# A transformer block in 64x64 products: `attend` and `combine` split over row halves, four PSUM pairs, small key weights, more warm-up

## The chip, the cores and the metric

One Trainium2 chip, all 8 cores, each with the same program on its own eighth of the columns. The time is device microseconds of the slowest core; the time before is the median of two runs.

## The reference

x is [1, 64, 96, 64] in float32: 64 rows s, 96 columns i, 64 channels. First attention along s, in each column by itself, with 8 heads of 32 channels and a sigmoid gate; then a mixture of 8 experts on every token, of which a softmax over the best two is taken.

```python
x = x + conv(_ln_c(x), ...)          # a LayerNorm again inside
t = tokens(x);  t = t + ffn(_ln_t(t), ...)

# conv: q, k, v = x @ Wq, x @ Wk, x @ Wv;  gate = sigmoid(x @ Wg + bg)
a = einsum('bsihc,btihc->bihst', q, k) / sqrt(32)
a = softmax(a + 1e9 * (mask - 1))
o = einsum('bihst,btihc->bsihc', a, v)
return (gate * o) @ Wo + bo

# ffn: E = 8 experts, 64 -> 256 -> 64, top 2
top_w, top_i = top_k(xf @ Wg + bg, 2);  w = one_hot(top_i) . softmax(top_w)
for e in range(8):
    h = gelu(xf @ W1[e] + b1[e])
    out = out + w[:, e:e+1] * (h @ W2[e] + b2[e])
```

## The kernel before

A core has 12 columns of 64 tokens, laid as 6 tiles p of 128 tokens (a column in each half of the rows) and 3 groups g of two tiles. All is float32, so TensorE passes each matmul twice: the profile counts two instructions, and as many weight loads, per `matmul` of the code.

Five engines each have one list, written out by hand, and wait for each other by semaphores: `block.sync` (SP, transfers), `block.gpsimd`, `block.scalar`, `block.vector`, `block.tensor`. The order of the calls at the end of each list is the order of the work; nothing reorders it. PSUM is eight banks. Three pairs of banks (0 to 5) go round by the table `TURNS` (L63): each entry is an operation, its number, and its pair, and `take_turn` (L709) makes TensorE wait until the readers of the last entry on the same pair have read. Banks 6 and 7 stand outside: `attend` and `out_project` share columns of bank 6 (`AO_BANK`), and `combine` goes to 6 or 7 by `Y_BANKS` (L73).

Attention. The keys aren't formed: Wk and Wq are multiplied once into key weights for each head (`key_weights`, L703, on a block-diagonal Wq that the host lays out, 160 KB for each of two transfers on ScalarE's queue), and `fill_keys` (L729) applies them to the normalised tokens z. `scores` (L766) writes a tile of 8 heads x 64 keys on 128 rows. VectorE adds the mask (`add_bias`, L471) and takes the maximum (L480), GpSimd subtracts it (`subtract_max`, L264), ScalarE takes the exponential, VectorE the sums and inverses, GpSimd normalises (L269). TensorE transposes the probabilities (`prob_transpose`, L777), ScalarE copies them (`probT_evac`, L340), and `attend` (L788) multiplies them with the values: two heads lie above each other on the 128 rows, and the values have zeros beside them, so that 128 rows contract into 64 output rows, a 128x64 tile. `apply_gate` (VectorE), `out_project` (L803, 128x64 tiles), `residual` (L499) and the second LayerNorm follow; its last step, `second_normalised` (L251), is GpSimd's.

Feed-forward. After `x2_transpose` (L812) and the copy `z2_evac` (VectorE) come 12 units u, four pairs of experts for each group: `hidden` (L833) fills a pair with 64x64 tiles, ScalarE takes the GELU in four pieces of 128x256 (L353), `combine` (L847) contracts 128 hidden rows into 64 channels for each expert, in 128x64 tiles, and `accumulate` (L562, VectorE) adds the results, weighted, expert 0 of the pair to x and expert 1 to `second_sum`. `add_sums` joins them and releases the store of the group. The routing weights are worked out on VectorE (`choose`) meanwhile; `weights_transpose` and `out_bias` add the experts' biases by a product.

Tile shape: an output of 64 rows takes half of the array's columns, a contraction over 64 rows half of its rows. So two 128x64 tiles or four 64x64 tiles can be at work at a time. Row halves write to different banks of a pair.

## Time and profile before

| | |
|---|---|
| median of two runs | 66.36 us (66.26 to 66.46) |
| the profiled execution, its own time | 65.69 us |
| its span, slowest core (core 4) | 63.8 us (cores 61.6 to 63.8) |
| TensorE busy | 52.5 us, 1260 matmuls |
| VectorE, ScalarE, GpSimd busy | 40.1, 39.2, 24.4 us |
| granted TensorE clock, mean of each core | 0.992 to 1.000 |

The span runs from the first to the last instruction on one core; the time holds in addition what lies around it. PE is TensorE's matmuls, PEld its weight loads, DVE VectorE, ACT ScalarE, POOL GpSimd; ACTq and SPq are DMA issues of these engines. A group or timeline row names the code line, the operation, the output and inputs, and the number of instructions (x16); 128*64 is the tile in the array, rows by columns, behind it the shape of the output. In square brackets or behind the last bar stands the idle time of the engine just before, with who ended it; "issue" is idle time in which the engine waited for nothing that the profile shows. A matmul's length holds its way through the array, so pace is read from start to start. In a windows row, busy time and count stand in the order PE, PEld, DVE, ACT, POOL, then the clock, the DMA engines' busy share and GB/s. The instruction queue q8 carries instruction code, 16 KB to a packet; its last figure is the share of 16 DMA engines' time in the window.

### The profile page before, as it was taken

How to read it: one execution, taken by the hardware profiler on the slowest of the kernel's cores; microseconds unless marked ns; L12 is line 12 of the kernel's file. 1: busy time of each engine (PE TensorE's matmuls, PEld its weight loads, DVE VectorE, ACT ScalarE, POOL GpSimd, SP SyncE). 2: the span in 40 equal slices, each digit the busy share in tenths (PEclk: the TensorE clock that was granted, in tenths of full speed). 3: DMA queues.
4: the chain of work that ended last, by engine and by line, in shares of the span. 5: the costliest groups of instructions: out<-in, count | busy, mean ns of one | idle time of the engine just before them, and what ended most of it. 6: DMA issues, size and time to landing. Idle time of an engine off the chain costs nothing.

```text
span 63.8 us, 2973 instructions; the slowest of 8 cores (61.6 to 63.8 us)
## 1 busy us (share of the span) xinstructions
PE 52.5 (82%) x1260; PEld 40.4 (63%) x1260; DVE 40.1 (63%) x169; ACT 39.2 (62%) x91; POOL 24.4 (38%) x39
## 2 busy tenths in 40 slices
PE   3825959996939997777797999999999999999900
PEld 2210437754616686655686979887899988797800
DVE  2966442289999998387660299703889149429560
ACT  0612232868694999798069919399932899793000
POOL 5718806006678999589539200000750000000000
PEclk9999999999999999999999999999999999999999
DMA  0767607989510000000000000000001000010001
GB/s 0 189 166 154 166 16 221 355 164 118 139 1 0 0 10 5 0 10 0 0 15 0 10 0 0 10 0 0 10 0 41 10 0 0 10 39 7 10 0 41
DMA packets 2261, 3.06 MB, mean 48 GB/s; under 512 B 840, under 2 KB 1864, under 8 KB 2120
## 3 DMA queue, kind: packets, MB, share of 16 engines
q1 hardware_dynamic: 1816, 2.42, 16.4%
q10 hardware_dynamic: 432, 0.46, 2.8%
q8 instruction: 10, 0.16, 1.2%
q14 instruction: 3, 0.02, 0.1%
HBM read 2.68 MB, written 0.20 MB: 45 GB/s over the span
## 4 chain that ended last, share of the span: by engine, by line
PE 71%; ACT 9%; DMA 7%; issue 5%; DVE 3%; ACTq 1%; DVEq 0%
PE ps L862 19%; PE ps L843 17%; DMA wqk_in<-in_wqk 7%; PE ps L738 6%; PE ps L799 5%; PE ps L784 5%; PE ps L774 4%; PE ps L752 3%; ACT keys L319 3%; ACT prob L338 3%; PE ps L818 2%; ACT probT L343 2%; PE ps L706 2%; PE ps L725 2%; PE ps L809 2%
## 5 line engine op out<-in xcount | busy, mean ns | idle before, releaser
L353 ACT ACTIVATE hid<-ps,const 128x256 f32<-128x256 f32 x48 | 18.2, 502 | 3.9 <-PE ps L843 3.9
L862 PE MATMUL ps<-w_sb,hid 128*64 128x64 f32 x384 | 12.9, 223 | 0.2
L862 PEld LDWEIGHTS ps<-w_sb,hid 128*64 128x64 f32 x384 | 12.0, 138 | 0.6 <-issue 0.5
L843 PE MATMUL ps<-z,w_sb 64*64 64x256 f32 x192 | 11.9, 380 | 0.0
L843 PEld LDWEIGHTS ps<-z,w_sb 64*64 64x64 f32 x192 | 7.7, 133 | 1.4 <-ACT hid L353 0.2
L267 POOL TENSOR_TENSOR score<-score,row_max 128x512 f32<-128x512 f32 x6 | 6.2, 1045 | 4.4 <-DVE row_max L482 4.4
L574 DVE SCALAR_TENSOR_TENSOR x_all<-ps,wexp,x_all 128x64 f32<-128x64 f32 x24 | 5.7, 279 | 3.1 <-PE ps L862 2.9
L272 POOL TENSOR_TENSOR prob<-prob,row_inv 128x512 f32<-128x512 f32 x6 | 6.3, 1044 | 2.0 <-DVE row_inv L490 2.0
L343 ACT ACTIVATE probT<-ps 128x512 f32<-128x512 f32 x6 | 3.6, 606 | 3.3 <-PE ps L784 3.2
L774 PE MATMUL ps<-keys,z_both 64*64 64x256 f32 x48 | 4.3, 430 | 1.6 <-ACT keys L319 1.6
L799 PE MATMUL ps<-probT,vals 128*64 128x64 f32 x96 | 4.3, 228 | 1.2 <-ACT probT L343 0.4
L478 DVE TENSOR_TENSOR score<-ps,mask_bias 128x512 f32<-128x512 f32 x6 | 4.1, 681 | 1.8 <-PE ps L774 1.5
L247 POOL TENSOR_SCALAR var_eps<-meanvar 128x2 f32<-128x2 f32 x3 | 0.7, 234 | 11.1 <-DVE meanvar L511 11.1
L319 ACT ACTIVATE keys<-ps 128x512 f32<-128x512 f32 x5 | 2.9, 595 | 3.3 <-PE ps L738 3.3
L799 PEld LDWEIGHTS ps<-probT,vals 128*64 128x64 f32 x96 | 3.4, 137 | 2.3 <-issue 1.1
L738 PE MATMUL ps<-z_both,wkey 64*64 64x256 f32 x48 | 4.2, 475 | 0.8 <-ACT z_both L314 0.8
L784 PE MATMUL ps<-ident,prob 64*64 64x64 f32 x192 | 4.5, 223 | 0.3 <-issue 0.3
L496 DVE SCALAR_TENSOR_TENSOR gated<-gate_t,ps 128x256 f32<-128x256 f32 x6 | 2.5, 421 | 3.1 <-PE ps L799 3.1
L784 PEld LDWEIGHTS ps<-ident,prob 64*64 64x64 f32 x192 | 3.7, 134 | 1.1 <-issue 0.5
L584 DVE SCALAR_TENSOR_TENSOR second_sum<-ps,wexp,second_sum 128x64 f32<-128x64 f32 x18 | 4.2, 274 | 0.0
L486 DVE TENSOR_REDUCE row_sum<-prob 128x8 f32<-128x512 f32 x6 | 4.1, 679 | 0.0
L706 PE MATMUL ps<-wqk_in 128*64 128x256 f32 x8 | 2.2, 660 | 2.2 <-DMA wqk_in<-in_wqk 2.2
(75 smaller groups left out, 84.1 us busy)
## 6 DMA issues: line engine op xcount, KB each, us to landing
w_sb<-in_w SPq DMA_DIRECT2D x1, 1024.0 KB, 6.5
w_sb<-in_w SPq DMA_DIRECT2D x1, 512.0 KB, 8.5
wqk_in<-in_wqk ACTq DMA_DIRECT2D x2, 160.0 KB, 3.9
wgvo_in<-in_wgvo SPq DMA_DIRECT2D x1, 320.0 KB, 4.3
mask_bias<-in_mask SPq DMA_DIRECT2D x1, 192.0 KB, 3.2
out<-x_all SPq DMA_DIRECT2D x3, 64.0 KB, 1.6
x_all<-in_x ACTq DMA_DIRECT2D x1, 128.0 KB, 3.2
x_all<-in_x SPq DMA_DIRECT2D x1, 64.0 KB, 3.0
```

The costliest lines, as they stand in the source:

```text
L267: g_.tensor_tensor(sc, sc, over_keys(row_max[:, p, :]), ALU.subtract).then_inc(sub_done, 1)
L272: g_.tensor_tensor(pr, pr, over_keys(row_inv[:, p, :]), ALU.mult).then_inc(prob_ready, 1)
L319: a_.activation(keys[:, g, i:HB:2, :], src, ACT.Copy).then_inc(key_read[g][i], 1)
L343: a_.activation(dst, pair_of(PROB_T, p)[:, :, 0:GT], ACT.Copy).then_inc(probT_read, 1)
L353: last = a_.activation(hid[:, m, e, :], pair_of(HIDDEN, u)[:, e, GT * f:GT * f + GT], ACT.Gelu, bias=col(K_B1 + 2 * (m % BP) + e))
L574: last = v_.scalar_tensor_tensor(x_all[:, k, :], y[:, k % GP, 0, :], wexp[:, k, 2 * pair:2 * pair + 1], x_all[:, k, :], ALU.mult, ALU.add)
L738: last = t_.matmul(dst[half(b), i, GT * (r // 2):GT * (r // 2) + GT], wkey[half(i), c], z_both[half(i), g, :], start=True, stop=True)
L774: last = t_.matmul(dst[half(ip), b, 0:GT], z_both[half(b), g, tok], keys[half(b), g, :, tok], start=True, stop=True)
L784: last = t_.matmul(dst[half(q), i, S * r:S * r + S], prob[half(i), p, c:c + S], ident[half(i), half(i)], start=True, stop=True)
L799: last = t_.matmul(att_ps[r:r + 2 * CH, b // 2, S * ip:S * ip + S], vals[:, p // GP, ip, HB * (p % GP) + b, :], probT[:, p, ip, b, :], sta ...
L843: last = t_.matmul(dst[half(b), e, GT * f:GT * f + GT], w1_sb[half(e), c:c + C], z2[half(e), g, :], start=True, stop=True)
L862: last = t_.matmul(ps[half(i), Y_BANKS[u], c:c + C], hid[:, 2 * u + f, e, tok], w2_sb[:, 2 * (2 * (u % EP) + f) + e, :], start=(f == 0), s ...
```

## The change

- `attend` contracts one head (64 keys) at a time on 64x64 tiles, the heads 0 to 3 on the upper and 4 to 7 on the lower rows; the values have their zeros in a three-part layout, and two heads accumulate. `out_project` gives the sum over each row half into its own bank, and `residual` adds the two, one after the other.
- `hidden` puts the two experts of a pair on the row halves of its output and the blocks of hidden rows in the banks; `combine` contracts 64 rows at a time and accumulates over four; w2 (four transfers) and b1 (copied by `bias_of_hidden`) are laid out for it.
- Banks 6 and 7 are a fourth pair; `attend`, `out_project` and `combine` take turns like all others. `TURNS` and the five lists have a new order.
- Wk and Wq are loaded without the block-diagonal zeros (one transfer and four), and `key_weights` is 16 products over 32 rows, copied at one go by ScalarE.
- `warm_up` has a smaller product, called 8 times ahead of the key weights and twice more each around `x_transpose(0)`.
- The first variance is VectorE's; `second_normalised` moves from GpSimd to VectorE. The last `accumulate` of a group follows `add_sums` and releases the store.

```diff
-    (X_T, 0, 0), (KEY, 0, 1), (X_T, 1, 2), (VAL, 0, 0), (SCORE, 0, 1), (KEY, 1, 2), (SCORE, 1, 1), (X_T, 2, 0),
-    (SCORE, 2, 2), (KEY, 2, 1), (GATE, 0, 0), (SCORE, 3, 2), (SCORE, 4, 1), (PROB_T, 0, 0), (SCORE, 5, 2),
-    (GATE, 1, 1), (GATE, 2, 0), (PROB_T, 1, 1), (VAL, 1, 0), (VAL, 2, 1), (PROB_T, 2, 2), (PROB_T, 3, 0),
-    (X2_T, 0, 2), (LOGIT, 0, 1), (PROB_T, 4, 0), (HIDDEN, 0, 2), (HIDDEN, 1, 1), (PROB_T, 5, 0), (X2_T, 1, 2),
-    (HIDDEN, 2, 1), (LOGIT, 1, 0), (W_T, 0, 2), (HIDDEN, 3, 0), (OUT_BIAS, 0, 1), (HIDDEN, 4, 2), (HIDDEN, 5, 1),
-    (HIDDEN, 6, 0), (W_T, 1, 2), (X2_T, 2, 1), (HIDDEN, 7, 0), (OUT_BIAS, 1, 2), (HIDDEN, 8, 1), (HIDDEN, 9, 2),
-    (LOGIT, 2, 0), (HIDDEN, 10, 0), (HIDDEN, 11, 1), (W_T, 2, 2), (OUT_BIAS, 2, 0),
+    (X_T, 0, 0), (KEY, 0, 1), (X_T, 1, 2), (X_T, 2, 3), (GATE, 0, 0), (SCORE, 0, 1), (KEY, 1, 2), (SCORE, 1, 0),
+    (GATE, 1, 1), (GATE, 2, 3), (SCORE, 2, 2), (SCORE, 3, 0), (KEY, 2, 1), (VAL, 0, 2), (VAL, 1, 3), (VAL, 2, 0),
+    (SCORE, 4, 1), (SCORE, 5, 1), (PROB_T, 0, 2), (PROB_T, 1, 3), (ATT, 0, 0), (ATT, 1, 2), (O_PROJ, 0, 1),
+    (PROB_T, 2, 3), (O_PROJ, 1, 0), (PROB_T, 3, 2), (ATT, 2, 3), (ATT, 3, 1), (O_PROJ, 2, 0), (PROB_T, 4, 2),
+    (O_PROJ, 3, 3), (X2_T, 0, 1), (ATT, 4, 0), (PROB_T, 5, 2), (LOGIT, 0, 3), (HIDDEN, 0, 1), (ATT, 5, 0),
+    (O_PROJ, 4, 3), (HIDDEN, 1, 2), (HIDDEN, 2, 0), (Y, 0, 3), (W_T, 0, 1), (Y, 1, 2), (OUT_BIAS, 0, 1),
+    (HIDDEN, 3, 3), (O_PROJ, 5, 0), (X2_T, 1, 2), (Y, 2, 1), (LOGIT, 1, 0), (HIDDEN, 4, 2), (Y, 3, 3), (HIDDEN, 5, 1),
+    (Y, 4, 0), (W_T, 1, 2), (HIDDEN, 6, 3), (Y, 5, 1), (OUT_BIAS, 1, 0), (HIDDEN, 7, 2), (X2_T, 2, 3), (Y, 6, 1),
+    (LOGIT, 2, 0), (HIDDEN, 8, 3), (Y, 7, 2), (HIDDEN, 9, 1), (HIDDEN, 10, 0), (W_T, 2, 3), (HIDDEN, 11, 2),
+    (Y, 8, 1), (Y, 9, 3), (OUT_BIAS, 2, 0), (Y, 10, 1), (Y, 11, 3),
 )
-Y_BANKS = (7, 7, 7, 6, 7, 6, 7, 6, 7, 6, 7, 6)
-AO_BANK = 6
+A_PAIRS = (2, 3)
+WARM_BANK = 2
...
+            w2_rows = w2.rearrange("p (r f e) c -> e p r f c", f=2, e=2)
+            for e in range(2):
+                for b in range(2):
+                    sp.dma_start(w2_sb[half(e), :, :, b, :], w2_rows[e, half(b)]).then_inc(w2_loaded, 16)
...
+            act.dma_start(wk_in[:, :, :], wqk[:, :, 0:C]).then_inc(wk_loaded, 16)
+            for r in range(HB):
+                rows = slice(CH * r, CH * r + CH)
+                act.dma_start(wq_in[rows, :, :], wqk[rows, :, C + C * r:2 * C + C * r]).then_inc(wq_loaded, 16)
+            def key_weights():
+                act.wait_ge(a_done, 1)
+                a_.activation(wkey[:, :].rearrange("p (r c) -> p r c", r=HB), a_banks, ACT.Copy, scale=score_scale).then_inc(wkey_ready, 1)
...
+                src = pair_of(VAL, g)[:, i, 0:GT].rearrange("p (b h c) -> p b h c", h=2, c=CH)
+                dst = vals[:, g, i, :, :, :].rearrange("p k j (h c) -> p (k j) h c", c=CH)[:, :, 0:3:2, :]
+                a_.activation(dst, src, ACT.Copy).then_inc(val_read[g][i], 1)
...
-                v_.tensor_tensor(x_all[:, p, :], x_all[:, p, :], oproj_ps, ALU.add).then_inc(res_done, 1)
+                src = pair_of(O_PROJ, p)
+                v_.tensor_tensor(x_all[:, p, :], x_all[:, p, :], src[:, 0, 0:C], ALU.add).then_inc(half_res, 1)
+                dve.wait_ge(half_res, p + 1)
+                v_.tensor_tensor(x_all[:, p, :], x_all[:, p, :], src[:, 1, 0:C], ALU.add).then_inc(res_done, 1)
...
+            def second_normalised(g):
+                dve.wait_ge(rstd2_ready, g + 1)
+                for k in range(GP * g, GP * g + GP):
+                    last = v_.tensor_scalar(xhat2[:, k, :], x_all[:, k, :], meanvar[:, 1, k, 0:1], rstd[:, 1, k:k + 1],
+                                            ALU.subtract, ALU.mult)
+                last.then_inc(xhat2_ready, 1)
...
+                if pair == EP - 1:
+                    dve.wait_ge(sums_added, g + 1)
                 for k in tiles:
-                    last = v_.scalar_tensor_tensor(x_all[:, k, :], y[:, k % GP, 0, :], wexp[:, k, 2 * pair:2 * pair + 1], x_all[:, k, :],
-                                                   ALU.mult, ALU.add)
+                    last = to_sum(x_all, k, 0)
                 last.then_inc(first_added, 1)
+                if pair == EP - 1:
+                    dve.wait_ge(first_added, u + 1)
+                    for k in tiles:
+                        last = to_sum(x_all, k, 1)
+                    last.then_inc(group_done, 1)
+                    return
...
-                    t_.matmul(ps[0:C, 7, 0:2 * P], warm[:, :], warm[:, :].unsqueeze(1).broadcast_to([P, 2 * P // C, C]), start=True, stop=True)
-
-            def key_weights(b):
-                pe.wait_ge(wqk_loaded[b], 16)
-                for copy in range(2):
-                    last = t_.matmul(ps[C * copy:C * copy + C, 6 + b, 0:HB * C], wqk_in[:, b, 0:C], wqk_in[:, b, C:], start=True, stop=True)
+                    t_.matmul(ps[0:C, WARM_BANK, 0:2 * C], warm[0:C, :], warm[0:C, :].unsqueeze(1).broadcast_to([C, 2, C]), start=True, stop=True)
+
+            def key_weights():
+                pe.wait_ge(wk_loaded, 16)
+                pe.wait_ge(wq_loaded, 16 * HB)
+                for b in range(2):
+                    for copy in range(2):
+                        for r in range(HB):
+                            rows = slice(CH * r, CH * r + CH)
+                            last = t_.matmul(a_banks[half(copy), r, half(b)], wk_in[rows, b, :], wq_in[rows, b, :], start=True, stop=True,
+                                             tile_position=(CH * r, C * copy))
...
+                elif TURNS[n][2] in A_PAIRS:
+                    pe.wait_ge(wkey_ready, 1)
...
+                dst = take_turn(ATT, p)
                 pe.wait_ge(probT_read, p + 1)
-                for q in range(2):
-                    pe.wait_ge(val_read[q], p // GP + 1)
+                for i in range(2):
+                    pe.wait_ge(val_read[g][i], 1)
                 if p == 0:
-                    pe.wait_ge(pads_zeroed, 2)
-                if p >= 1:
-                    pe.wait_ge(res_done, p)
+                    pe.wait_ge(pads_zeroed, 1)
                 for ip in range(2):
-                    for b in range(HB):
-                        r = 2 * CH * (b % 2)
-                        last = t_.matmul(att_ps[r:r + 2 * CH, b // 2, S * ip:S * ip + S], vals[:, p // GP, ip, HB * (p % GP) + b, :],
-                                         probT[:, p, ip, b, :], start=True, stop=True)
+                    for h in range(2):
+                        for j in range(2):
+                            for q in range(2):
+                                last = t_.matmul(dst[half(j), q, S * ip:S * ip + S], vals[half(q), g, ip, k, j, CH * h:CH * h + 2 * CH],
+                                                 probT[half(q), p, ip, 2 * j + h, :], start=(h == 0), stop=(h == 1))
                 last.then_inc(att_done, 1)
...
-                        last = t_.matmul(oproj_ps[half(i), :], gated[:, p, f, half(i)], wo_half[:, f, :], start=(f == 0), stop=(f == 1))
+                        for r in range(2):
+                            last = t_.matmul(dst[half(i), r, 0:C], gated[half(r), p, f, half(i)], wo_half[half(r), f, :],
+                                             start=(f == 0), stop=(f == 1))
...
+                dst = take_turn(Y, u)
                 pe.wait_ge(gelu_done, 2 * u + 2)
                 if u == 0:
-                    pe.wait_ge(w2_loaded, 16)
-                earlier = [n for n in range(u) if Y_BANKS[n] == Y_BANKS[u]]
-                if earlier:
-                    pe.wait_ge(second_added, earlier[-1] + 1)
-                elif Y_BANKS[u] == AO_BANK:
-                    pe.wait_ge(res_done, TILES)
+                    pe.wait_ge(w2_loaded, 16 * 4)
                 for k in range(GP):
-                    for e in range(2):
-                        c = P * k + C * e
-                        for f in range(2):
+                    for f in range(2):
+                        for b in range(2):
                             for i in range(2):
                                 tok = slice(P * k + S * i, P * k + S * i + S)
-                                last = t_.matmul(ps[half(i), Y_BANKS[u], c:c + C], hid[:, 2 * u + f, e, tok],
-                                                 w2_sb[:, 2 * (2 * (u % EP) + f) + e, :], start=(f == 0), stop=(f == 1))
+                                for e in range(2):
+                                    last = t_.matmul(dst[half(i), e, C * k:C * k + C], hid[half(e), 2 * u + f, b, tok],
+                                                     w2_sb[half(e), u % EP, f, b, :], start=(f + b == 0), stop=(f + b == 2))
                 last.then_inc(combine_done, 1)
...
```

The list of TensorE in the new order, one name for each call:

warm_up(8), key_weights, warm_up(2), x_transpose(0), warm_up(2), fill_keys(0), x_transpose(1), (2), fill_gate(0), scores(0), fill_keys(1), scores(1), fill_gate(1), (2), scores(2), (3), fill_keys(2), fill_values(0), (1), (2), scores(4), (5), prob_transpose(0), (1), attend(0), (1), out_project(0), prob_transpose(2), out_project(1), prob_transpose(3), attend(2), (3), out_project(2), prob_transpose(4), out_project(3), x2_transpose(0), attend(4), prob_transpose(5), logits(0), hidden(0), attend(5), out_project(4), hidden(1), (2), combine(0), weights_transpose(0), combine(1), out_bias(0), hidden(3), out_project(5), x2_transpose(1), combine(2), logits(1), hidden(4), combine(3), hidden(5), combine(4), weights_transpose(1), hidden(6), combine(5), out_bias(1), hidden(7), x2_transpose(2), combine(6), logits(2), hidden(8), combine(7), hidden(9), (10), weights_transpose(2), hidden(11), combine(8), (9), out_bias(2), combine(10), (11).

On GpSimd the order is subtract_max(0) to (3), normalise(0), (1), subtract_max(4), normalise(2), (3), subtract_max(5), normalise(4), second_rstd(0), normalise(5). ScalarE takes gate_tanh(0) ahead of the second z and gate_tanh(1), (2) ahead of the first exponential, the six val_evac between the exponentials, probT_evac(0) and (1) ahead of the fifth exponential, and all six probT_evac ahead of the first GELU. VectorE takes add_bias(3) ahead of maximum(2), add_bias(4) behind the first two inverses, and add_bias(5) behind inverse(3).
## Rows read from the trace of the kernel before

**Rows 1.** The page: busy times, instruction queue, and the chain of waits by engine.
```profile
PE 52.5 (82%) x1260; PEld 40.4 (63%) x1260; DVE 40.1 (63%) x169; ACT 39.2 (62%) x91; POOL 24.4 (38%) x39
...
q8 instruction: 10, 0.16, 1.2%
...
PE 71%; ACT 9%; DMA 7%; issue 5%; DVE 3%; ACTq 1%; DVEq 0%
```

**Rows 2.** Windows by stage; (x) counts the instructions running in each.
```profile
31.23:60.74 29.51, 28.67 (x792) 25.04 (x792) 17.27 (x99) 20.33 (x56) 5.20 (x9) 1.00 0.04 9
13.00:25.00 12.00, 10.21 (x250) 6.91 (x243) 11.46 (x23) 9.72 (x21) 8.87 (x9) 1.00 0.34 53
...
60.74:63.80 3.06, 0.00 (x0) 0.00 (x0) 0.95 (x5) 0.00 (x0) 0.00 (x0) 1.00 0.07 21
```

**Rows 3.** Timeline of TensorE, 53.5 to 58.6 us: start, length, line, operation, count.
```profile
55.66 2.08 PE L862 MATMUL ps<-w_sb,hid 128*64 128x64 f32 x64
57.67 0.45 PE L883 MATMUL ps<-b_rows,wexpT 64*64 64x64 f32 x8
58.05 0.56 PE L862 MATMUL ps<-w_sb,hid 128*64 128x64 f32 x11
```

**Rows 4.** Timeline of TensorE, 20.9 to 24.6 us.
```profile
21.20 0.69 PE L799 MATMUL ps<-probT,vals 128*64 128x64 f32 x16
21.85 0.69 PE L784 MATMUL ps<-ident,prob 64*64 64x64 f32 x32
22.48 0.45 PE L809 MATMUL ps<-wo_half,gated 128*64 128x64 f32 x8
```

**Rows 5.** Timeline of TensorE, whole span; idle time before, and its releaser, in brackets.
```profile
25.16 0.69 PE L784 MATMUL ps<-ident,prob 64*64 64x64 f32 x30 [0.32 <-issue]
...
30.30 0.21 PE L818 MATMUL ps<-ident,xhat 64*64 64x64 f32 x1 [0.32 <-issue]
...
35.12 0.34 PE L799 MATMUL ps<-probT,vals 128*64 128x64 f32 x5 [0.38 <-issue]
```

**Rows 6.** Windows from 0 to just before each stall, TensorE alone.
```profile
0.00:24.90 24.90, 19.29 (x334) 1.00 0.47 109
...
0.00:35.00 35.00, 27.30 (x583) 1.00 0.34 79
```

**Rows 7.** DMA, 22:24 (slices, queue), 36:38 (slices), core 1 30:32 (queue); slices 0.05 us.
```profile
DMA  0000000090000000000000000000000000000000
...
q8 instruction: 1, 0.02, 4.5%
...
DMA  0000009000000000000000000000000000000000
...
q8 instruction: 1, 0.02, 3.0%
```

**Rows 8.** Windows from one 125th product to the next, TensorE alone.
```profile
25.16:30.30 5.14, 3.90 (x125) 1.00 0.02 3
...
44.69:48.56 3.87, 3.75 (x133) 1.00 0.08 21
```

**Rows 9.** Timeline, 0 to 20 us.
```profile
1.16 0.95 ACTq L302 DMA_DIRECT2D wqk_in<-in_wqk  x2
...
8.77 1.98 PE L738 MATMUL ps<-z_both,wkey 64*64 64x256 f32 x16 [0.75 <-ACT z_both L314]
...
13.02 0.69 DVE L478 TENSOR_TENSOR score<-ps,mask_bias 128x512 f32<-128x512 f32 x1 [1.51 <-PE ps L774]
...
15.68 1.07 PE L738 MATMUL ps<-z_both,wkey 64*64 64x256 f32 x16
```

**Rows 10.** Group of one line: count, busy us, mean ns, idle before.
```profile
L267 POOL TENSOR_TENSOR score<-score,row_max 128x512 f32<-128x512 f32 x6 | 6.2, 1045 | 4.4 <-DVE row_max L482 4.4
```

**Rows 11.** Timeline, 60 to 66 us.
```profile
61.50 0.29 DVE L595 TENSOR_TENSOR x_all<-x_all,second_sum 128x128 f32<-128x128 f32 x1
```

More of the change, by code:

```diff
@@ L153, in build @@
         key_read = [[sem(f"key{g}{i}_read") for i in range(2)] for g in range(NG)]
[L154 removed]
+        val_read = [[sem(f"val{g}{i}_read") for i in range(2)] for g in range(NG)]
         gate_ready = sem("gate_ready")
@@ L371, in _ @@
             z_evac(1)
-            val_evac(0, 1)
-            val_evac(0, 0)
+            gate_tanh(0)
+            z_evac(2)
+            key_evac(1, 0)
             key_evac(1, 1)
-            key_evac(1, 0)
-            z_evac(2)
+            gate_tanh(1)
+            gate_tanh(2)
             exps(0)
@@ L674, in _ @@
             accumulate(2)
+            read_logits(1)
+            add_sums(0)
+            choose(1)
             accumulate(3)
-            add_sums(0)
+            choice_weights(1)
+            second_normalised(2)
             accumulate(4)
             accumulate(5)
+            add_out_bias(1)
             z2_evac(2)
-            add_out_bias(1)
+            accumulate(6)
             read_logits(2)
+            add_sums(1)
             choose(2)
-            accumulate(6)
             accumulate(7)
             choice_weights(2)
-            add_sums(1)
             accumulate(8)
@@ L751, in fill_values @@
                             tok = slice(P * k + S * i, P * k + S * i + S)
-                            last = t_.matmul(dst[half(q), i, P * k:P * k + P], z_both[half(i), g, tok], wv[half(i), q, :, :], start=True, stop=True)
+                            last = t_.matmul(dst[half(q), i, P * k:P * k + P], z_both[half(i), g, tok], wgvo_in[half(i), HC + P * q:HC + P * q + P],
+                                             start=True, stop=True)
                 last.then_inc(val_done, 1)
@@ L839, in hidden @@
                 for f in range(2):
-                    for b in range(2):
-                        for e in range(2):
+                    for e in range(2):
+                        for b in range(2):
                             c = P * (2 * (2 * pair + f) + e) + C * b
-                            last = t_.matmul(dst[half(b), e, GT * f:GT * f + GT], w1_sb[half(e), c:c + C], z2[half(e), g, :],
+                            last = t_.matmul(dst[half(e), b, GT * f:GT * f + GT], w1_sb[half(b), c:c + C], z2[half(b), g, :],
                                              start=True, stop=True)
@@ L895, in _ @@
             scores(1)
-            x_transpose(2)
-            scores(2)
-            fill_keys(2)
-            fill_gate(0)
-            scores(3)
-            scores(4)
-            prob_transpose(0)
-            scores(5)
             fill_gate(1)
             fill_gate(2)
-            attend(0)
-            prob_transpose(1)
-            out_project(0)
+            scores(2)
+            scores(3)
+            fill_keys(2)
+            fill_values(0)
             fill_values(1)
             fill_values(2)
+            scores(4)
@@ L911, in _ @@
+            scores(5)
+            prob_transpose(0)
+            prob_transpose(1)
+            attend(0)
             attend(1)
+            out_project(0)
             prob_transpose(2)
             out_project(1)
+            prob_transpose(3)
             attend(2)
-            prob_transpose(3)
+            attend(3)
             out_project(2)
-            attend(3)
+            prob_transpose(4)
+            out_project(3)
             x2_transpose(0)
-            out_project(3)
+            attend(4)
@@ L920, in _ @@
+            prob_transpose(5)
             logits(0)
-            prob_transpose(4)
             hidden(0)
+            attend(5)
+            out_project(4)
             hidden(1)
-            prob_transpose(5)
-            attend(4)
+            hidden(2)
             combine(0)
-            out_project(4)
+            weights_transpose(0)
+            combine(1)
+            out_bias(0)
+            hidden(3)
+            out_project(5)
             x2_transpose(1)
-            hidden(2)
+            combine(2)
@@ L930, in _ @@
             logits(1)
-            weights_transpose(0)
-            attend(5)
-            combine(1)
-            hidden(3)
-            out_bias(0)
             hidden(4)
+            combine(3)
             hidden(5)
+            combine(4)
+            weights_transpose(1)
             hidden(6)
-            out_project(5)
-            combine(2)
-            combine(3)
-            combine(4)
             combine(5)
-            weights_transpose(1)
+            out_bias(1)
+            hidden(7)
@@ L945, in _ @@
             x2_transpose(2)
-            hidden(7)
-            out_bias(1)
+            combine(6)
+            logits(2)
             hidden(8)
+            combine(7)
             hidden(9)
-            logits(2)
-            combine(6)
-            combine(7)
             hidden(10)
+            weights_transpose(2)
             hidden(11)
-            weights_transpose(2)
             combine(8)
```

243 lines of the change are left out of this document (122 added, 121 removed).

## The prediction

> **What bounds the kernel now.** I read the chain of waits first: 71% of it is TensorE [rows 1]. The windows by stage say where. From 13 to 25 us VectorE is busy for 11.46 of 12.00 us; from 31.23 to 60.74, the feed-forward part, TensorE for 28.67 of 29.51, VectorE for 17.27 and ScalarE for 20.33; the last 3.06 us hold no product [rows 2]. So the stretch from 31 to 61 is TensorE's.
>
> What is the pace there? I read start against start, as a matmul's own time holds its drain. Two `combine` on 128x64 tiles, 64 instructions, run from 55.66 to 57.67, 2.01 us, and the 8 instructions of `out_bias` on 64x64 tiles, between two tall groups, take 0.38 us [rows 3]. In `combine` two tiles work side by side, so 32 turns; `out_bias` has 4 turns of two. With s for a turn over 64 columns and d for the change of shape, 32s + d = 2.01 and 4s + d = 0.38: s = 0.058, d = 0.15 us. `prob_transpose`, 32 instructions, four tiles at a time, starts at 21.85 and its follower at 22.48; `attend`, 16 instructions, two at a time, at 21.20 and 21.85 [rows 4]. Both have 8 turns, 0.63 and 0.65 us: four small tiles cost what two tall ones do.
>
> A second limit shows already. Three times TensorE stands still inside one operation with nothing to wait for: in `prob_transpose` until 25.16, in `x2_transpose` until 30.30, in `attend` until 35.12 [rows 5]. By the first 334 products had started and by the last 583 [rows 6]; 125 of them ran between the first two stops [rows 8], so they are 125 and 124 apart. A product is a weight load and a matmul, so 250 instructions and a few waits; it is the step of the instruction queue's packets, 10 in all [rows 1]. One such packet starts at 22.40 (slice 8 of a window of 2.00 us from 22) and takes 4.5% of 16 engines x 2.00 = 1.44 us; the next block of products starts at 25.16, 1.3 us after its end. Released at 35.12, the queue starts its next packet at 36.30 [rows 7]. So **a block of 125 products can't be done faster than 1.2 us + the packet + 1.3 us**: 3.9 us with a packet of 1.44, 3.5 with the 0.96 of core 1 (3.0% of the same) [rows 7]. The kernel stays just outside: one block takes 5.14 us and stalls, one 3.87 and doesn't [rows 8] (its 133 count the products still running at the edges).
>
> **The change, part by part.**
>
> *Array time*: nil. `combine` goes from 16 to 32 tile products of two passes each, four at once instead of two: 16 turns before and after, 0.93 us. So with `attend` (8 turns) and `out_project` (4).
>
> *Changes of shape*: from 31.23 on `attend`, `out_project` and `combine` form six tall groups, with 11 changes: 11 x 0.15 = 1.6 us. Twelve more lie in VectorE's stretch, and hide there. All go.
>
> *Instructions*: `combine` +384 matmuls (12 units of 32 now [rows 3]), `attend` +96, `out_project` +48, key weights +24, warm-up +20: 1260 [rows 1] become 1832, with as many weight loads, 14 to 15 packets for 10. From `logits(0)` on there are 1832 - 704 = 1128 where 792 ran [rows 2]. A `hidden` has 16 instructions over 256 columns, as the key product of 15.68, 1.07 us with a drain of some 0.2 [rows 9]: 0.87. So a `hidden` and a `combine` have 80 products in 1.8 us, 125 in 2.8 us, and supply wants 3.5 to 3.9. This is what becomes late next.
>
> *Start*: the key product takes 1.98 us at 8.77 and 1.07 at 15.68, though the clock column reads 1.00 in both [rows 9]; by the durations the first ran at 1.2 GHz, the second at 2.4. Unbroken work now begins some 3 us sooner, so `fill_keys(0)` and `scores(0)` shrink by up to 0.9 and 0.4 us, the transposes about them by 0.5. Against it, `warm_up(2)` stands ahead of `x_transpose(0)`, some 0.85 us at the low clock. ScalarE's queue issues five weight transfers for two, 0.47 us each [rows 9]: the last leaves at 1.16 + 5 x 0.47 = 3.5 us, 1.4 us later than the second now, and carries 16 KB where that carried 160; no row shows how long so small a load takes. Ends +0.9 (all of the warm-up's price, none of the clock) and -1.8 us; I take -0.9, as the clock's part is the larger in the rows. The first variance on VectorE (a hop less) is in this; `bias_of_hidden`, four copies, lies in VectorE's wait for scores. SP issues w2 in four parts, with the b2 rows behind them; the first `combine` comes behind the `attend` of 35.12 [rows 5] and the transfers are issued by 12 us, so 20 us cover them.
>
> *Attention*: `residual` becomes two dependent adds: six more on VectorE, at most 0.29 us each, the time of its last and larger add [rows 11]; `second_normalised` (six operations) goes from GpSimd to VectorE. VectorE is full until 25 us, but idle for 12 us of the feed-forward part [rows 2], which covers the later ones; the first group's four are on the path to z2, up to 1.2 us, against a hop and GpSimd's slower passes saved. GpSimd now takes `subtract_max(2)` and `(3)` ahead of `normalise(0)`, 1.04 us each [rows 10]: the first transposes come no sooner, the last ones 2 to 4 us sooner. `gate_tanh` stands ahead of the second keys and the exponentials on ScalarE, where `val_evac` stood. Four rotating pairs free `attend(p)` of the wait for `residual(p-1)`. Net of these alone: +1.2 to -2 us, which the walk below works out.
>
> *End*: `accumulate(11)` closes the group itself, where `add_sums(2)`, 0.29 us [rows 11], stood behind it; but `accumulate(10)` and `add_sums(2)` must now fit into one `combine` of 0.93 us. Ends -0.3 and +0.3; I keep the 3.06 us.
>
> **The sum.** From `add_bias(0)` at 12.1 (13.02 [rows 9] less 0.9) I lead the lists of VectorE, GpSimd and ScalarE on, each operation at its row's duration behind its releaser: `maximum(3)` ends at 17.5, `subtract_max(3)` at 19.0, `normalise(0)` and `(1)` at 20.0 and 21.0, `add_bias(4)` at 19.7. On this lies the supply. The blocks end at products 334, 459, 583 and 708 as now. Product 334 falls in `prob_transpose(1)`; its packet is asked for half a block earlier, while `scores(5)` waits for `add_bias(4)`, so it starts near 20.3 and is there by 22.9. Half a block on, `attend(1)` waits for ScalarE's copy (23.8): 459 at 27.1. Product 583, in `prob_transpose(4)`, at 30.9. The next request waits at `attend(4)` for the copy of that transpose: product 708, in `logits(0)`, at 35.2. Eight blocks more at 3.6 us, between the two measured and nearer the short, as small tiles empty the queue faster after a release: 1706 at 64.0. The last 126 products are two `combine`, 1.85 us, and 0.2 of drain: 66.1. With 3.06, the span is 69.1 us against 63.8, +5.3. The profiled execution took 65.69, so 71.0; the median is 0.67 above it: **71.7 us**.
>
> **The rivals.**
>
> *Supply keeps up.* Then the drains count. With z2 at 30.5: twelve units of 1.8 us, the rest of TensorE's list 3.6, waits 0.9 (the list now is 26.1 of the 29.5 us, leaving 3.4, less 1.6 for shapes and 0.9 of stalls): 56.6; with 0.2 + 3.06 + 1.9 + 0.67 **62.4 us**. For it: a block of 3.87 us passed without an idle row [rows 8]. Against it: the releases that follow each packet [rows 5, 7]. The Trainium skill, "Runtime: NRT & Kernel Launch", section "Instruction fetch mechanics", says that the cost of crossing a 16 KiB boundary is mostly hidden. By that rule the sum would be this one; the trace has it hidden at most crossings and not at these three. Chance 12%.
>
> *Supply nearly keeps up.* The 1.2 us between release and packet may be the time in which the queue drains; halved, and with packets of 0.96, a block takes 2.9 to 3.0 us: 708 at 33.5, eight blocks 24.0, then the same 5.1 + 1.9 + 0.67: **65.2 us**, no change. Chance 13%.
>
> *Accumulating small tiles take turns.* Two row halves now add into two banks at the same columns; if that lets only two run, `combine` doubles, 12 x 0.93 = +11 us on the first rival: 73.6. Against it: `hidden` and the transposes write from both row halves at s already. Chance 4%.
>
> *The change misses its aim*: the PE doesn't get warm (72.6, inside my case, one chance in three of it), or the drains were hidden (64.0, inside the first rival).
>
> **How the numbers follow.** My case has 71%: 3.6 us for a block gives 71.7, 3.9 gives 74.1, 3.3 gives 69.3. The range, 66 to 74.5, takes in these, the third rival and the upper part of the second; the first is left out. A measurement of this kernel tells 2% (1.3 us) from no change. Faster: the first rival and a little of the second, 0.13. Within 2%: 0.12. Slower: 0.75.
>
> **What would show it.** Right: TensorE idle "by issue" at every 125th product, 14 or 15 packets, each with a release some 1.3 us behind its end, and TensorE busy for well under nine tenths from `logits(0)` on. Wrong: `hidden` and `combine` back to back at 1.8 us a unit without such gaps. Shapes: no step of 0.15 us between operations. Start: `fill_keys(0)` near 1.1 us. Tiles: an uninterrupted `combine` in 0.93 us.

## The result, and the profile after

The change makes the kernel slower: 76.12 us median of eleven runs (75.17 to 76.71), where ten runs of the kernel before gave 66.36 (64.93 to 70.15). The ratio is 1.158, 95% interval 1.149 to 1.167: +9.8 us by the medians, where +5.3 was forecast and 74.5 us was the top of the range. The profiled execution took 75.94 us, its slowest core (core 4) 74.1 us (cores 71.9 to 74.1). In many runs of the changed kernel and its variants some cores were granted a lower clock than the rest; so beside the times the text uses **undisturbed spans**: the median span of those cores of all runs of a kernel whose mean granted clock was 0.99 or more. It is 62.3 us for the kernel before and 72.8 for the changed one. Single cores lie up to 3 us to either side of it.

The page, beside [rows 1]: 572 matmuls more, four packets more on the instruction queue, and "issue" now 13% of the chain.

```profile
PE 54.5 (74%) x1832; PEld 44.9 (61%) x1832; DVE 42.7 (58%) x185; ACT 37.9 (51%) x90; POOL 20.0 (27%) x32
...
q8 instruction: 14, 0.23, 1.4%
...
PE 65%; issue 13%; DMA 6%; ACTq 4%; DVE 4%; ACT 3%; DVEq 0%
```

TensorE's busy time hardly rose (52.5 to 54.5 us) while the span rose by 10.3: the engine stands idle. Its timeline says how, as [rows 5] did before:

```profile
30.17 0.33 PE L861 MATMUL ps<-wo_half,gated 64*64 64x64 f32 x4 [1.05 <-issue]
...
34.01 0.52 PE L832 MATMUL ps<-ident,prob 64*64 64x64 f32 x20 [1.21 <-issue]
...
38.13 0.28 PE L883 MATMUL ps<-const,z 64*64 64x8 f32 x2 [1.57 <-issue]
...
46.31 0.66 PE L896 MATMUL ps<-z,w_sb 64*64 64x256 f32 x8 [1.45 <-issue]
...
61.52 0.93 PE L911 MATMUL ps<-w_sb,hid 64*64 64x64 f32 x49 [1.00 <-issue]
...
65.04 2.09 PE L911 MATMUL ps<-w_sb,hid 64*64 64x64 f32 x128
66.93 0.42 PE L932 MATMUL ps<-b_rows,wexpT 64*64 64x64 f32 x8
...
68.64 1.97 PE L911 MATMUL ps<-w_sb,hid 64*64 64x64 f32 x117 [0.93 <-issue]
```

Each of these stops lies inside one operation, with buffers free and inputs there. Windows of TensorE alone, columns as in [rows 6], count them:

```profile
38.13:68.64 30.51, 25.88 (x1005) 1.00 0.03 9
42.31:46.31 4.00, 2.56 (x126) 1.00 0.02 4
```

1005 products in 30.51 us, eight blocks of about 125, are 3.8 us a block. From 20 us on the waits "by issue" sum to 8.6 us on core 4 (6.1 to 9.3 over the cores), against 1.0 before (0 to 1.0). In the second window the engine is busy for 2.56 us and stands for the rest. The DMA view of 42 to 46 us shows its packet, in slices of 0.1 us:

```profile
DMA  0000000000000000060000000000000000000000
...
q8 instruction: 1, 0.02, 1.6%
```

It starts 1.4 us after the first product of the new block, at 42.31, lasts 1.6% of 16 x 4 us = 1.0 us, and TensorE goes on 1.6 us after its end. Over the eight blocks these three parts are 1.3, 1.1 and 1.4 us in the mean (1.0 to 1.8, 0.9 to 1.4, and 1.2 to 1.6). The start of the kernel is late too; the timeline, beside [rows 9]:

```profile
1.17 0.64 ACTq L301 DMA_DIRECT2D wk_in<-in_wqk  x1
...
1.84 2.86 ACTq L304 DMA_DIRECT2D wq_in<-in_wqk  x4
...
8.89 0.73 PE L751 MATMUL ps<-wq_in,wk_in 32*64 32x64 f32 x32 [4.25 <-DMA wq_in<-in_wqk]
...
9.56 0.90 PE L742 MATMUL ps<-warm 64*64 64x128 f32 x3
...
11.87 1.98 PE L786 MATMUL ps<-z_both,wkey 64*64 64x256 f32 x16
...
16.55 0.69 DVE L486 TENSOR_TENSOR score<-ps,mask_bias 128x512 f32<-128x512 f32 x1 [1.00 <-PE ps L822]
```

The first `add_bias` comes at 16.55 us, where it came at 13.02. The products of the key weights wait 4.25 us for the narrow transfers.

### The profile page after: what moved, and what is told of

It reads as the page before. It is cut to its first block, busy times and chain, and to the rows that moved or that the text cites. A ratio compares the mean times of both kernels' runs of the same rounds, so it can differ in the third digit from the quotient of the medians.

```text
span 74.1 us, 4139 instructions; the slowest of 8 cores (71.9 to 74.1 us)
## 1 busy us (share of the span) xinstructions
PE 54.5 (74%) x1832; PEld 44.9 (61%) x1832; DVE 42.7 (58%) x185; ACT 37.9 (51%) x90; POOL 20.0 (27%) x32
## 4 chain that ended last, share of the span: by engine, by line
PE 65%; issue 13%; DMA 6%; ACTq 4%; DVE 4%; ACT 3%; DVEq 0%
PE ps L896 16%; PE ps L911 16%; DMA wq_in<-in_wqk 6%; PE ps L786 5%; PE ps L822 5%; PE ps L849 5%; PE ps L832 4%; ACTq L304 3%; PE ps L861 2%; PE ps L742 2%; PE ps L811 2%; PE ps L773 2%; DVE x_all L590 2%; ACT keys L321 1%; PE ps L751 1%
## 5 line engine op out<-in xcount | busy, mean ns | idle before, releaser
L357 ACT ACTIVATE hid<-ps,b_sb 128x256 f32<-128x256 f32 x48 | 18.6, 475 | 10.8 <-PE ps L896 10.7
L911 PE MATMUL ps<-w_sb,hid 64*64 64x64 f32 x768 | 14.9, 220 | 2.5 <-issue 2.3
L911 PEld LDWEIGHTS ps<-w_sb,hid 64*64 64x64 f32 x768 | 13.8, 134 | 3.8 <-issue 3.4
L896 PE MATMUL ps<-z,w_sb 64*64 64x256 f32 x192 | 14.3, 383 | 2.2 <-issue 2.1
L590 DVE SCALAR_TENSOR_TENSOR x_all<-ps,wexp,x_all 128x64 f32<-128x64 f32 x30 | 7.1, 280 | 11.1 <-PE ps L911 10.8
L742 PE MATMUL ps<-warm 64*64 64x128 f32 x24 | 5.8, 421 | 1.0 <-DVE warm L634 1.0
L742 PEld LDWEIGHTS ps<-warm 64*64 64x64 f32 x24 | 4.7, 222 | 1.1 <-DVE warm L634 1.0
L849 PE MATMUL ps<-probT,vals 64*64 64x64 f32 x192 | 4.1, 221 | 0.6 <-issue 0.3
L849 PEld LDWEIGHTS ps<-probT,vals 64*64 64x64 f32 x192 | 3.7, 134 | 1.1 <-issue 0.9
L490 DVE TENSOR_REDUCE row_max<-score 128x8 f32<-128x512 f32 x6 | 4.0, 681 | 0.1
```

The source lines that it names most:

```text
L357: last = a_.activation(hid[:, m, b, :], pair_of(HIDDEN, u)[:, b, GT * f:GT * f + GT], ACT.Gelu, bias=b1_sb[:, u % EP, f, b:b + 1])
L590: return v_.scalar_tensor_tensor(total[:, k, :], y[:, e, k % GP, :], wexp[:, k, 2 * pair + e:2 * pair + e + 1], total[:, k, :], ALU.mult, ...
L742: t_.matmul(ps[0:C, WARM_BANK, 0:2 * C], warm[0:C, :], warm[0:C, :].unsqueeze(1).broadcast_to([C, 2, C]), start=True, stop=True)
L849: last = t_.matmul(dst[half(j), q, S * ip:S * ip + S], vals[half(q), g, ip, k, j, CH * h:CH * h + 2 * CH], probT[half(q), p, ip, 2 * j + h ...
L896: last = t_.matmul(dst[half(e), b, GT * f:GT * f + GT], w1_sb[half(b), c:c + C], z2[half(b), g, :], start=True, stop=True)
L911: last = t_.matmul(dst[half(i), e, C * k:C * k + C], hid[half(e), 2 * u + f, b, tok], w2_sb[half(e), u % EP, f, b, :], start=(f + b == 0), ...
```

## The experiments

Two suspects stood at first: the late start (narrow transfers), and the number of instructions of `combine`. Against the second stood that four small tiles may themselves run slower. Later ones ask what the order of the lists costs. The kernel before took 64.95 us beside the first batch (wide, tall, both, and the waits), 65.04 beside the second, and 65.26 beside the third (the last three kernels). The diffs are shortened: semaphore increments and layout calls are left out, and a loop may stand as a comment.

**The changed kernel with wide transfers.**

```diff
-            act.dma_start(wk_in[:, :, :], wqk[:, :, 0:C])
-            for r in range(HB): act.dma_start(wq_in[rows, :, :], wqk[rows, :, C + C * r:2 * C + C * r])
+            for b in range(2): act.dma_start(wqk_in[:, b, :], wqk[:, b, :])
```

> The changed kernel with Wk and Wq loaded by the two wide transfers of before (160 KB each) in place of one of 64 KB and four narrow ones; the same 32 small key-weight products read them there. Theory A (late key weights and instruction supply add up): key weights start near 6.3 instead of 8.9 us, all that follows moves up with them, 73.5 us (72.8 to 74.3). Theory B (supply alone sets the time, the late start is absorbed): 75.8 to 76.4 us, as changed.

Measured: 73.57 us, ratio 1.132 (1.116 to 1.148); the first `add_bias` at 12.1 to 13.5 us over the cores, for 15.2 to 16.6. The stops of TensorE stay: 4.1 to 8.9 us of waits "by issue" over the cores. So the late transfers cost some 2.6 us (undisturbed 72.8 to 70.5, 2.3), and the larger part lies elsewhere. Theory A.

**The changed kernel with `hidden` and `combine` as before** (128x64 tiles for `combine`, w2 and b1 laid out as before; 1448 matmuls).

```diff
-    t_.matmul(dst[half(i), e, ...], hid[half(e), 2 * u + f, b, tok], w2_sb[half(e), ...])    # for f, b, i, e
+    t_.matmul(dst[half(i), 0, c:c + C], hid[:, 2 * u + f, e, tok], w2_sb[:, ...])            # for e, f, i
```

> The changed kernel with hidden, GELU, combine and the layouts of w2 and b1 as before: combine again in 128x64 tiles, 384 matmuls instead of 768, in bank 0 of its pair; order, four pairs, attend and the start stay changed. Theory A (supply): 768 instructions fewer, 11 or 12 packets instead of 14, blocks no longer the limit from logits(0) on: 69.5 us (68.5 to 71), which is the late start alone. Theory B (the new order and turns of banks cost the time): 75 us or more. Theory C (shape changes matter more than supply): slower than the changed kernel, 77 us.

Measured: 71.39 us, ratio 1.096 (1.078 to 1.113), 11 packets. Back on tall tiles, with the changes of shape back too, it is 4.7 us faster than the changed kernel's 76.12; undisturbed 67.8, 5.0 less. The median lies just above the upper end of theory A, far below the other two. The waits "by issue" from 20 us on fall to 2.8 to 4.1 us.

**Both edits together** (the two diffs above).

> Both edits: wide transfers of Wk and Wq, and combine in 128x64 tiles, the rest as changed. Theory A: the two costs are apart and add: 66.8 us (66 to 68), about the kernel before. Theory B (order and turns cost the time): 72 us or more.

Measured: the best run 68.25 us, the median 72.59. In the profiled execution all clocks are 0.99 to 1.00 and the cores take 64.5 to 66.5 us; in others some cores have 0.82 to 0.86 and take 69 to 72. The undisturbed span is 65.6: 2.2 less than with tall tiles alone. There the two edits add up, as theory A says; the median by itself would fall to theory B, by the cores at the low clock.

**Waits put into the old `combine`**, 64 satisfied waits in each, to have the instructions without the tiles.

```diff
                         for f in range(2):
+                            for _ in range(8): pe.wait_ge(w2_loaded, 16)
```

> The kernel before, with 64 more instructions in each combine on TensorE's list that compute nothing: waits for the w2 transfer, long landed, 768 in all, as many as the change adds to combine. Tiles, order, transfers as before. Theory A (supply): a unit of hidden and combine holds 160 instructions and a block of 256 takes 3.6 to 3.9 us, so 2.4 us a unit for 2.0: 70.5 us (69 to 72.5), with 13 packets and a stop behind each in the feed-forward part. Theory B (not the number of instructions but the small tiles cost the time): 66.4 to 67.2 us, with no new stops.

Measured: 100.0 us, ratio 1.549; neither theory had it. The timeline of core 4:

```profile
74.44 3.21 PE L864 MATMUL ps<-w_sb,hid 128*64 128x64 f32 x28 [0.15 <-issue]
77.58 2.96 PE L843 MATMUL ps<-z,w_sb 64*64 64x256 f32 x32
80.38 0.39 PE L873 MATMUL ps<-ident,wexp 64*64 64x64 f32 x8
```

28 instructions with the 56 waits among them take 3.14 us from start to start; without waits they are 14 turns of 0.058, 0.8 us. That is some 42 ns for a wait, 32 of the 35 us. The granted clock fell too, to 0.75 to 0.85 in the mean of every core, and the two `hidden` of the second row take 2.80 us for 1.74. The instruction queue brought 11 packets and not the 13 that were expected. So these waits are no neutral filling, and the run says nothing on the supply.

**Small tiles, half the instructions.** In the changed kernel each product of `combine` takes both blocks of w2, 128 columns, with the first block of hidden rows. The time in the array is the same; half of the hidden rows is left out of the sum.

```diff
-    t_.matmul(dst[half(i), e, C * k:C * k + C], hid[half(e), 2 * u + f, b, tok], w2_sb[half(e), u % EP, f, b, :])   # for f, b, i, e
+    t_.matmul(dst[half(i), e, 2 * C * k:2 * C * k + 2 * C], hid[half(e), 2 * u + f, 0, tok], w2_sb[half(e), u % EP, f, :, :])   # for f, i, e
```

> The changed kernel with each pair of matmuls of combine on the two blocks of hidden rows replaced by one of 128 columns on the first block: the tiles (64x64, four at a time), the column turns of the array, order and banks stay, the instructions of combine go from 768 matmuls to 384. The sums leave out half of the hidden rows. Theory A (the count of instructions costs the time): as e2_tall, 4.5 us under the changed kernel beside it, ratio to before 1.09 to 1.11. Theory B (small accumulating tiles cost the time): no gain over the changed kernel, ratio 1.15 to 1.17.

Measured: 72.78 us, with some cores at a lowered clock in every run. A core at full clock tells it. First its span and mean granted clock, then its TensorE:

```profile
core 0: 66.7 us, clock 1.000
...
46.99 1.14 PE L910 MATMUL ps<-w_sb,hid 64*64 64x128 f32 x32
47.86 1.13 PE L896 MATMUL ps<-z,w_sb 64*64 64x256 f32 x16
49.00 1.10 PE L910 MATMUL ps<-w_sb,hid 64*64 64x128 f32 x32
```

`combine` takes 0.87 us from start to start, as four tiles side by side should, and core 0 takes 66.7 us where it took 74.0 in the changed kernel, both with the same late start (undisturbed 66.3 for 72.8). That is 1.5 us under the 67.8 of the tall `combine` on the same number of packets: about what the changes of shape were forecast to cost. By the median, 3.3 us under the changed kernel, it lies between the two theories; by the cores at full clock the gain is larger than theory A asks. **So the small tiles are no burden; their number is.**

**Twice the instructions, tall tiles.** In the kernel before each product of `combine` is cut into two of 32 columns.

```diff
+                        for h in range(2):
-  t_.matmul(ps[..., c:c + C], hid[...], w2_sb[..., :])
+  t_.matmul(ps[..., c + CH * h:c + CH * h + CH], hid[...], w2_sb[..., CH * h:CH * h + CH])
```

> The kernel before, with each matmul of combine (64 columns) cut into two of 32 columns: tall tiles, order and banks as before, 768 matmuls instead of 384 and as many weight loads, the same columns. Theory A (count of instructions): blocks of 125 products at 3.7 us from the first combine on, 1252 products from there: 70 to 72 us. Theory B (small tiles cost, the count doesn't): 66 to 67 us. If a turn of 32 columns is no shorter than one of 64, the array itself needs 11 us more, 76 us: the pace between two stops tells.

Measured: 76.05 us, ratio 1.174 (1.166 to 1.182), but not by supply: waits "by issue" of 0 to 1.1 us only from 20 us on.

```profile
39.98 2.01 PE L863 MATMUL ps<-w_sb,hid 128*64 128x32 f32 x64
41.92 1.09 PE L843 MATMUL ps<-z,w_sb 64*64 64x256 f32 x16
```

64 instructions take 1.94 us with the change of shape, what 64 of full width did [rows 3]: a turn costs 0.058 us with 32 columns as with 64. The array's time doubled, and the supply kept up with the slower stream. The third outcome that was stated is the one that came.

**The changed kernel with wide transfers and all of `combine`, `attend` and `out_project` tall.**

```diff
-    (h, j, q:) t_.matmul(dst[half(j), q, ...], vals[half(q), g, ip, k, j, ...], probT[half(q), p, ip, 2 * j + h, :], start=(h == 0), stop=(h == 1))
+    (b:) t_.matmul(dst[r:r + 2 * CH, 0, ...], vals[:, g, ip, HB * k + b, :], probT[:, p, ip, b, :], start=True, stop=True)
```

> The changed kernel with wide transfers of Wk and Wq, and combine, attend and out_project all in 128x64 tiles (values, w2 and b1 laid out as before, one residual add); the new order, four pairs and warm-up stay. 1304 matmuls. Theory A (the 2 to 3 us by which e3_wide_tall still trails before are the extra instructions of attend and out_project): hidden(0) starts by 31.8, ratio 0.98 to 1.00. Theory B (they are the new order's): ratio 1.03 to 1.05.

Measured: 72.82 us, ratio 1.124 (1.113 to 1.135). In every run at least half of the cores were at a lowered clock. Span and clock of two cores of one execution:

```profile
core 0: 70.4 us, clock 0.836
...
core 4: 65.1 us, clock 0.997
```

Undisturbed it takes 65.1 us, 0.5 less than with small `attend` and `out_project`: those two cost little. That figure rests on five cores of 64.3 to 66.2 us, so 0.5 is not clear of their spread. The waits "by issue" fall from 3.4 to 4.9 us to 0 to 1.1, and yet the span hardly moves: most of those stops cost nothing there. But it is 2.8 us above the kernel before, on the same number of packets; theory B.

**The wide version without the two `warm_up(2)`.**

```diff
-            warm_up(2)
             x_transpose(0)
-            warm_up(2)
             fill_keys(0)
```

> The changed kernel with the wide transfers, without the two warm_up(2) about x_transpose(0). Theory A (they cost their length on TensorE's path, and the clock rises in the run of real products anyway): the first add_bias at 12.5 instead of 13.0 on average, 0.5 us gained of 73.6 at most, ratio 1.12 to 1.13. Theory B (they bring the clock's rise forward): it rises later, add_bias later, ratio 1.14.

Measured: 72.8 us, ratio 1.123 (1.114 to 1.132); the first `add_bias` at 11.9 to 12.9 us, median 12.1 for 13.0. `fill_keys(0)` still takes 1.98 us. The undisturbed span is 69.4 us for 70.5. The extra warm-ups cost what they take, and brought no sooner end to the slow products. Theory A.

**The kernel before with the start edits alone, on wide transfers**: small key products, one copy, the small first warm-up, the first variance on VectorE.

```diff
+            first_variance(0)                      # VectorE, for GpSimd
-            warm_up(2); key_weights(0); key_weights(1)
+            warm_up(8); key_weights()              # 16 products over 32 rows
```

> The kernel before with the start edits alone, on the two wide transfers of before: sixteen small key products over 32 rows, one copy of their result, eight small warm-up products, the first variance on VectorE; no warm-up around the first transpose, all else as before. Theory A (the start edits are worth what the variant of the changed kernel without the extra warm-ups showed, first add_bias at 12.1 against 13.0): some 0.9 us less, 64.1 us beside 65.0. Rival B (VectorE, full until 25 us, and the code supply of the feed-forward part set the end, and take the gain back): 65.0, with the first add_bias early all the same.

Measured: **63.84 us, ratio 0.980 (0.973 to 0.988)**: faster than the kernel before. Theory A. The first `add_bias` comes at 12.21 on core 4, the span is 61.8 us for 63.8; undisturbed 61.3 for 62.3.

**The same with the narrow transfers** (and the variance on GpSimd).

```diff
-            for b in range(2): act.dma_start(wqk_in[:, b, :], wqk[:, b, :])
+            act.dma_start(wk_in[:, :, :], wqk[:, :, 0:C])
+            for r in range(HB): act.dma_start(wq_in[rows, :, :], wqk[rows, :, C + C * r:2 * C + C * r])
```

> The kernel before with the changed kernel's narrow transfers of the key weights (one of 64 KB and four over 32 rows each) and its small key products; the variance stays on GpSimd, and there is no warm-up around the first transpose. Theory A (the narrow transfers land some 3 us late, whatever the order of the rest): first add_bias near 16, 68 us beside 65.0. Rival B (the lateness comes from the changed kernel's order and warm-ups): first add_bias by 13.5, 65.5 us at most.

Measured: 66.58 us, ratio 1.025 (1.019 to 1.031): 2.7 us above the version with wide ones (undisturbed 63.9, 2.6 more). The first `add_bias` comes at 14.0 to 15.0 us over the cores. Between the two theories: the lateness comes from the transfers, but it is under the 3 us taken, and the start edits that remain give part of it back. The variance, on GpSimd here, is in these 2.7 us too; the same pair of the changed kernel, which differs in the transfers alone, gave 2.3 to 2.6.

```profile
1.17 0.64 ACTq L302 DMA_DIRECT2D wk_in<-in_wqk  x1
1.84 2.83 ACTq L305 DMA_DIRECT2D wq_in<-in_wqk  x4
...
8.57 0.74 PE L712 MATMUL ps<-wq_in,wk_in 32*64 32x64 f32 x32 [3.92 <-DMA wq_in<-in_wqk]
```

**The new order with tall tiles, wide transfers and no extra warm-up** (the diff is against the version with all three tall).

```diff
-            warm_up(2)
             x_transpose(0)
-            warm_up(2)
             fill_keys(0)
```

> The changed kernel with wide transfers and with combine, attend and out_project on 128x64 tiles as before, and now also without the two warm_up(2); 1296 matmuls. It differs from the kernel before only in the order of the lists, the four pairs, the small key products and the engines of a few small operations. Theory A (the 2 us that its sister had above the kernel before on cores at full clock are partly the warm-ups, 0.8 us): cores at full clock 64.5 us against 65.3. Rival B (all of it is the new order of the attention walk): 65.3 again. In both, cores with a clock of 0.84 stay near 70.

Measured: 69.28 us median, with lowered clocks in two of the four runs (71.3 and 71.6, the others 67.1 and 67.3); undisturbed 64.4, 0.7 under its sister. Theory A. What is left against the 61.3 of the old order with the same start, 3.1 us, is the order's, with its pairs and the few operations that changed engine; these were not taken apart. TensorE of core 4, 64.4 us at clock 1.000:

```profile
19.66 0.66 PE L811 MATMUL ps<-keys,z_both 64*64 64x256 f32 x8 [1.35 <-ACT keys L315]
21.13 0.66 PE L811 MATMUL ps<-keys,z_both 64*64 64x256 f32 x8 [0.80 <-DVE score L478]
22.35 1.18 PE L821 MATMUL ps<-ident,prob 64*64 64x64 f32 x64 [0.55 <-ACT vals L321]
...
32.65 0.66 PE L882 MATMUL ps<-z,w_sb 64*64 64x256 f32 x8
```

and in the old order with the same start, core 4 too:

```profile
18.62 0.69 PE L794 MATMUL ps<-ident,prob 64*64 64x64 f32 x32
...
30.67 1.94 PE L853 MATMUL ps<-z,w_sb 64*64 64x256 f32 x32
```

The new order has all scores ahead of the first `prob_transpose`, `scores(4)` and `(5)` wait for the second half of the keys and, on the same pair, for each other's reader, and the first `prob_transpose` for ScalarE's copy of the values: 2.7 us of waiting in these rows. The first `hidden` starts 2.0 us later (32.65 for 30.67); the list behind it took 0.6 us more.

**Put together**, in undisturbed spans: the start edits by themselves 62.3 to 61.3, -1.0; the order, its pairs and engines to 64.4, +3.1; the warm-ups to 65.1, +0.7; the narrow transfers +2.6, measured in the old order (with the variance), 67.7; and what is left to 72.8, +5.1, are the small products: supply, less the gain in shape. The version with tall `combine` and all else as changed took 67.8, which fits. The first and the last terms rest on many cores, the warm-ups' on five; not every combination was run.

## Why the prediction was wrong

**Right: the mechanism, and its count.** TensorE stops "by issue" at nearly every 125th product; 14 or 15 packets were said and 14 came; from `logits(0)` on it is busy for 85% of the time, under the nine tenths (25.88 of 30.51 us); `combine` undisturbed takes (66.93 - 65.04) / 2 = 0.94 us where 0.93 was said; the steps of 0.15 us between operations are gone. The sign was right, and the rival on which supply keeps up is refuted by 8.6 us of stops, and by the 5.0 us that came back with half of the products of `combine`. The Trainium skill, "Runtime: NRT & Kernel Launch", section "Instruction fetch mechanics", says that the cost of crossing a 16 KiB boundary is mostly hidden; this trace doesn't agree, with stops of up to 1.57 us at nearly every one from 30 us on.

**Wrong: the term "Start".** I took -0.9 us, with ends of -1.8 and +0.9; it was +3.5, outside both: 4.4 us, the largest of the misses. Three parts of it failed.
- *The issue of narrow transfers*: priced at the 0.47 us of a wide one [rows 9]; the first took 0.64 and the four 2.86 us together, 0.7 each. The last left at 4.7 us, not 3.5.
- *Their landing*: I wrote that no row shows it and then gave it no width in the range. The last was there at 8.89, so some 4.8 us after the start of its issue for 16 KB, where the two of 160 KB took 3.9 in the kernel before: a small load landed no sooner. The two kernels with the old order price the two errors together at 2.7 us, the variance included.
- *The clock*: I took it that unbroken work from 1 us on would make `fill_keys(0)` short. It still took 1.98 us, at the low level by its duration, as in [rows 9]. Late key weights leave TensorE idle for 4.25 us ahead of it; but with wide transfers, and with the warm-ups or without them, it took 1.98 us all the same. The extra warm-ups cost 0.7 to 1.1 us, which I had set against a gain that didn't come.

**Wrong: the block at 3.6 us.** I took 1.2 us + packet + 1.3 and went toward the short end, saying that small tiles empty the queue sooner. Eight blocks took 30.51 us, 3.8 each: +1.7 us. The parts were 1.3 + 1.1 + 1.4 in the mean: the request came no sooner than before. The upper end of my own sum (3.9) was nearer than its lower (3.5).

**Hidden: the order.** The walk from `add_bias` to the feed-forward part took 21.6 us to product 710 (38.13 - 16.55), 1.5 less than mine (35.2 - 12.1), as supply set it in both. What I did not see is that the new order, with its pairs and changed engines, is slower than the old one by some 3 us where supply does not set the pace, because I only led it on under the supply, and never beside the old order without it.

**Wrong by a little: the end.** I kept 3.06 us between the last product and the end; it is 3.5. `accumulate(10)` and `add_sums(2)` didn't fit into one `combine`:

```profile
70.12 0.47 DVE L590 SCALAR_TENSOR_TENSOR second_sum<-ps,wexp,second_sum 128x64 f32<-128x64 f32 x2
70.69 0.29 DVE L625 TENSOR_TENSOR x_all<-x_all,second_sum 128x128 f32<-128x128 f32 x1
71.12 0.99 DVE L590 SCALAR_TENSOR_TENSOR x_all<-ps,wexp,x_all 128x64 f32<-128x64 f32 x4
```

The last `accumulate` starts 0.5 us after the last product's end and takes both experts one behind the other.

The span by these terms: 69.1 forecast, product 708 late by 2.9 (the start's 4.4, less 1.5 in the walk), the eight blocks 1.7, the end 0.4: 74.1. The start's 4.4 us alone would take the forecast of 71.7 us to 76.1, the measured time, but that meets so well by chance: the other misses, of either sign, nearly cancel. The forecast's own case in which TensorE doesn't get warm did come, at 72.6 us; the transfers' issue and landing, which it left at nothing or too short, were the larger part.

## What to carry to other kernels

Count TensorE's instructions against time: where a matmul and its weight load do little work, 125 products in less than some 3.8 us stop the engine, however well the tiles fill the array, so cut the number first and the tile second. Price a transfer by a row of its own shape: a narrow one with fewer bytes can be issued slower and land no sooner than a wide one with zeros in it. An edit that bundles several ideas may hold a good one; here the start edits on wide transfers (small key products, one copy, the small warm-up, the variance on VectorE) make the kernel 2% faster (1.2 to 2.7%) with nothing else changed; which part of these start edits gives it was not separated.

## What the runs showed of the hardware

- A turn of float32 products in the array takes 0.058 us with 32 columns as with 64; at 128 columns in small tiles it takes twice as long (0.87 us for 32 instructions, four at once).
- A satisfied wait on TensorE isn't free: eight of them between every two products cost some 42 ns each (28 instructions with 56 waits in 3.14 us for 0.8).
- Four transfers over 32 rows, 16 KB each, took ScalarE's queue 0.7 us apiece, and the key products that wait for them started at 8.6 and 8.9 us on core 4 of the two kernels; two of 160 KB over all rows took 0.47 us apiece, and theirs started at 4.6 and 6.1 us (the kernel with the start edits, core 4).
- In 36 of 43 runs of the new order and its variants some cores had a mean granted clock of 0.82 to 0.92 (0.81 on core 6 of the changed kernel from 42 to 70 us). In the runs of the old order whose clocks are on record no core fell below 0.97, the one with waits put in apart. Where supply sets the pace that costs nothing (cores 6 and 7 of the changed kernel, at 0.92, took 73.4 and 73.0 us, inside the others' 71.9 to 74.1); where the array does, it cost 5 us (70.4 against 65.1 in one execution). What in the new order brings it on was not found: its tall version has no more instructions than the kernel with the start edits, which ran at 0.99 to 1.00 on all cores in all of its six runs.
